# A four-layer graph network: x by dst gathered in the edges' own order, a third sort, the dense pass moved beside the row gather

### What is the reference?

```python
edge_index = jnp.stack([src, dst])
x = ln(x + L0(x, edge_index, edge_attr_16))   # segment_sum over src of MLP([x[dst], edge_attr_16])
x = ln(x + L1(x, edge_index))                 # attention over the edges of each src, 4 heads; messages from x[dst]
x = ln(x + L2(x, src, dst, edge_weight))      # segment_sum over src of x[dst] * edge_weight, times a matrix
x = ln(x + L3(x, edge_attr_32, edge_index))   # segment_sum over dst of relu(x[src] + edge_attr_32), then an MLP
# L3's last step: out = relu(MLP((1 + eps) * x + agg))
```

### What does the change do?

- GpSimd starts with 200 indirect transfers that fetch x by dst in the edges' own order straight into the attribute rows, which grow from 50 to 81 values; attN is stored in eight pieces. The sorted gather then brings x by dst along, ScalarE copies it out, and the separate sorted gather of x by dst is gone.
- A third sort, on VectorE between the two others, ranks the edges, so that the dst sort needs no gathered rows.
- The dense pass leaves the front of the kernel. It runs after the third layer, interleaved by the new `FILL` with the fourth layer's row gather; `put(0, ...)` then starts behind both.
- `row4` becomes `row5` with a zeroed last third. The third layer's updates are scattered there instead of to `upd`; the row transfer to DRAM (`to4`) comes ahead of the first `final` and does not wait for them; the layer norm that uses them ("other", 2) comes after the row gather.
- The rows of a block lie together for each partition in DRAM; the mask scan is cut into pieces of 448.

```diff
-ATT = 16 + 32 + 1 + 1
+EG = 8
+ER8 = ER // EG
+XD, A16, A32, AW = 0, F, F + 16, 2 * F + 16
+ATT = AW + 1
 ROW4 = 2 * F
+ROW5 = 3 * F
...
-FILL = (0, 50, 5)
+FILL = (150, 57, 57, 57, 57, 57, 57)
...
             for b in range(NB):
+                step(b % 2, "to_row4", "to4", b)
+            for b in range(NB):
                 step(b % 2, "mlp", "last", 0, b)
                 step(b % 2, "final", "final", 0, b)
-        for b in range(NB):
-            step(b % 2, "ln_rows", "other", L, b)
-            if L == 2:
-                step(b % 2, "to_row4", "to4", b)
+        else:
+            for b in range(NB):
+                step(b % 2, "ln_rows", "other", L, b)
+    before["dense"] = [Count(*now[l]) for l in range(2)]
     for b in range(NB):
...
     for b in range(NB):
+        step(b % 2, "ln", "other", 2, b)
         step(b % 2, "mlp", "last", 1, b)
...
-        row4 = dram("row4", (ROWS, ROW4))
+        row5 = dram("row5", (ROWS, ROW5))
+        thirds = row5.rearrange("n (t f) -> (n t) f", f=F)
...
+            sp.dma_start(nat_dst, dst.rearrange("(p r) -> p r", r=ER)).then_inc(ids_in, 16)
+            sp.wait_ge(keys_set, 1)
+            flat_keys(flat_src, src, src_in)
+            flat_keys(flat_dst, dst, dst_in)
...
-            sp.wait_ge(nat_rows, 4)
-            sp.dma_start(attN.rearrange("(p r) w -> p (r w)", r=ER), nat_att).then_inc(attn_out, 16)
...
             for b in range(NB):
-                sp.dma_start(upd.rearrange("(b p r) w -> b p (r w)", b=NB, p=P)[b], RI[0][:, :]).then_inc(zeroed, 16)
+                sp.dma_start(upd.rearrange("(b p r) w -> b p (r w)", b=NB, p=P)[b], zeros).then_inc(zeroed, 16)
+                sp.dma_start(row5.rearrange("(b p r) w -> b p (r w)", b=NB, p=P)[b].rearrange("p (t q) -> p t q", t=3),
+                             zeros.rearrange("p (t q) -> p t q", t=1).to_broadcast([P, 3, W])).then_inc(zeroed, 16)
...
-            for b in range(NB):
-                sp.wait_ge(ga[b % 2], 16 * C * KB * (uses(b) + 1))
-                sp.dma_start(rows128(attS, b), kview(att_buf[b % 2])).then_inc(atts_out[b % 2], 16)
+            sp.wait_ge(nat_rows, 3)
+            for i in range(EG):
+                sp.wait_ge(ax[i], 16 * ER8)
+                sp.dma_start(attN.rearrange("(p r) w -> p (r w)", r=ER)[:, i * ER8 * ATT:(i + 1) * ER8 * ATT],
+                             nat_att[:, i * ER8 * ATT:(i + 1) * ER8 * ATT]).then_inc(attn_out, 16)
             after_sort(1, 2)
             masks_out(1)
             after_list(0, 3)
...
+                    sp.wait_ge(act_n[(NB - 1) % 2], before["msg", 2, NB - 1].act + 1)
+                    for b in range(NB):
...
+                        edge_rows(b)
                         sp.wait_ge(act_n[b % 2], before["to4", b].act + 2)
...
-                        if b + 2 < NB:
-                            sp.wait_ge(pe_n[b % 2], before["other", L, b].pe + 1)
-                            sp.dma_start(kview(RI[b % 2][:, :]), rows128(upd, b + 2)).then_inc(ld_n[b % 2], 16)
+                        sp.dma_start(row5.rearrange("(p m) w -> p m w", p=P)[:, b * KB * C:(b + 1) * KB * C, 0:ROW4],
+                                     r4_buf[b % 2].rearrange("p (m w) -> p m w", w=ROW4)).then_inc(r4_out[b % 2], 16)
...
-
-            pool.wait_ge(attn_out, 16)
+            pool.wait_ge(ids_in, 16)
+            for r in range(ER):
+                gather(nat_att[:, r * ATT + XD:r * ATT + XD + F], x, nat_dst, r, ax[r // ER8])
...
+            pool.wait_ge(attn_out, 16 * EG)
             pool.wait_ge(idx_rdy, 1)
             for b in range(NB):
                 if b >= 2:
                     pool.wait_ge(atts_out[b % 2], 16 * uses(b))
-                    pool.wait_ge(dcol, b - 1)
+                    pool.wait_ge(d_rows, b - 1)
...
-            pool.wait_ge(dcol, NB + 1)
             for b in range(NB):
                 for i, m in tiles(b):
-                    gather(D[:, b * W + i * F:b * W + (i + 1) * F], x, dG, m, gx[1])
-            for b in range(NB):
-                for i, m in tiles(b):
-                    gather(T2[:, b * W + i * F:b * W + (i + 1) * F], x, sG, m, gx[0])
+                    gather(S[:, b * W + i * F:b * W + (i + 1) * F], x, sG, m, gx)
...
-                pool.wait_ge(table_out, L + 1)
                 nb = C * NT // BG
+                to, at_ = (thirds, home3) if L == 2 else (upd, home)
                 if L == 0:
...
+                pool.wait_ge(table_out, L + 1)
...
-                                scatter(upd, home, (i - 2) * BG + m, G[(i - 2) % 4][:, m * F:(m + 1) * F], ss[i - 2])
+                                scatter(to, at_, (i - 2) * BG + m, G[(i - 2) % 4][:, m * F:(m + 1) * F], ss[i - 2])
...
-            for l in range(DL):
-                pool.wait_ge(dst_[l], 16 * dense_blocks(l))
-            put(0, final_s, sU, range(EARLY))
             for b in range(2):
                 pool.wait_ge(r4_out[b], 16 * uses(NB + 1 - b))
             for b in range(NB):
                 if b >= 2:
-                    pool.wait_ge(act_n[b % 2], before["from4", b - 2].act + 2)
+                    pool.wait_ge(act_n[1], before["from4", b - 2].act + 1)
+                    pool.wait_ge(dve_n[1], before["from4", b - 2].dve + 1)
                 for i, m in tiles(b):
-                    gather(g4_buf[b % 2][:, i * ROW4:(i + 1) * ROW4], row4, jI, m, g4[b % 2])
-            put(0, final_s, sU, range(EARLY, NB))
+                    gather(g4_buf[b % 2][:, i * ROW5:(i + 1) * ROW5], row5, jI, m, g4[b % 2])
+            for l in range(DL):
+                pool.wait_ge(dst_[l], 16 * dense_blocks(l))
+            put(0, final_s, sU, range(NB))
...
+            def dense_some(k):
+
+                if at[0] == 0:
+                    for l in range(2):
+                        wait_pe(l, before["dense"][l].pe)
+                    for i in range(DL):
+                        act.dma_start(dR[i], xrows(x, i)).then_inc(dld[i], 16)
+                for i, n in order[at[0]:at[0] + k]:
+                    dense(i, n)
+                at[0] += k
+
+            for b in range(NB):
+                act.wait_ge(ga[b % 2], 16 * C * KB * (uses(b) + 1))
+                act.dma_start(rows128(attS, b), att_buf[b % 2]).then_inc(atts_out[b % 2], 16)
+                nc.scalar.activation(blk(D, b).rearrange("p (m f) -> p m f", f=F),
+                                     att_buf[b % 2].rearrange("p (m w) -> p m w", w=ATT)[:, :, XD:XD + F], ACT.Copy).then_inc(d_rows, 1)
...
+                dense_some(FILL[b])
+                n = before["from4", b]
+                wait_pe(1, n.pe)
+                act.wait_ge(g4[b % 2], 16 * C * KB * (uses(b) + 1))
+                copy(1, HB[1].rearrange("p (m f) -> p m f", f=F), g4_buf[b % 2].rearrange("p (m w) -> p m w", w=ROW5)[:, :, 0:F])
                 for v, o in enumerate((T1, D)):
-                    wait_pe(l, n.pe + v + 1)
-                    copy(l, blk(o, b), ps[l][v][:, 0:W])
+                    wait_pe(1, n.pe + v + 1)
+                    copy(1, blk(o, b), ps[1][v][:, 0:W])
+            dense_some(len(order))
+            for i in range(ND - DL, ND):
+                dense_store(i)
             for b in range(NB):
+                act_ln(b % 2, before["other", 2, b], zero_c)
                 act_last(1, b)
...
+                dense_some(FILL[b])
+                n = before["from4", b]
+                begin(1, n)
+                pe.wait_ge(act_n[1], n.act + 1)
+                turn_tiles(1, 0, lambda k: HB[1][:, k * P:(k + 1) * P])
+                pe.wait_ge(dve_n[1], n.dve + 1)
+                turn_tiles(1, 1, lambda k: X3[1][:, k * P:(k + 1) * P])
+            dense_some(len(order))
             begin(1, before["sums", 3])
             carries(shf)
             carries(shb)
+            for l in range(DL):
+                pe.wait_ge(dact[l], D_ACT * dense_blocks(l))
+                pe.wait_ge(ddve[l], D_DVE * dense_blocks(l))
...
                 l = b % 2
+                pe_ln(l, before["other", 2, b], blk(D, b))
...
-                v.tensor_tensor_scan(PF[:, :], NS[:, :], NS[:, :], 1.0, ALU.mult, ALU.min)
-                link(v.tensor_tensor_scan(QB[:, ::-1], NE[:, ::-1], NE[:, ::-1], 1.0, ALU.mult, ALU.min))
-
+                h = W // 2
+                for k in range(2 * NB):
+                    a, z = k * h, J - k * h
+                    v.tensor_tensor_scan(PF[:, a:a + h], NS[:, a:a + h], NS[:, a:a + h],
+                                         PF[:, a - 1:a] if k else 1.0, ALU.mult, ALU.min)
+                    link(v.tensor_tensor_scan(QB[:, z - h:z][:, ::-1], NE[:, z - h:z][:, ::-1], NE[:, z - h:z][:, ::-1],
+                                              QB[:, z:z + 1] if k else 1.0, ALU.mult, ALU.min))
...
+            link(v.tensor_copy(tmp, index2[:, 0:SC]))
+            pack(low, tmp, va[:, 0:SC])
+            r = net_sort(1, 15)
+            link(v.tensor_scalar(pay.bitcast(I32), r[:, 0:SC].bitcast(I32), 32767, None, ALU.bitwise_and))
...
```

(164 more changed lines are left out.)

173 lines of the change are left out of this document (72 added, 101 removed).

### What does the profiler show before the change?

The page is one execution under the profiler, slowest core; times in us unless marked ns, Lnnn a source line. Parts: engine busy times, 40 slices in busy tenths (PEclk is TensorE's granted clock), DMA queues, the critical chain, the costliest instruction groups (busy, mean ns, idle before and its releaser), DMA issues.

```text
span 2599.8 us, 13229 instructions
## 1 busy us (share of the span) xinstructions
PE 973.6 (37%) x3762; PEld 586.7 (23%) x3762; DVE 1136.8 (44%) x2057; ACT 514.8 (20%) x889; POOL 1551.8 (60%) x1489
## 2 busy tenths in 40 slices
PE   0126664543151774236375425565610000270000
PEld 0014432322131443123123113333400000140000
DVE  8778887877987335003547103622140000630000
ACT  1016764321020222111001203232300101020000
POOL 0077777777777754730003740477787777877777
PEclk9999997555565887768677857798865555595555
DMA  4214433121111211010001013202521111000000
GB/s 138 101 40 117 118 103 79 45 47 29 21 25 26 70 40 49 12 40 14 19 0 54 13 27 106 55 13 57 151 71 22 25 25 25 12 12 11 11 11 11
DMA packets 140286, 120.04 MB, mean 46 GB/s; under 512 B 30522, under 2 KB 122615, under 8 KB 139831
## 3 DMA queue, kind: packets, MB, share of 16 engines
q1 hardware_dynamic: 79054, 65.53, 8.4%
q0 software_dynamic: 47040, 27.92, 6.2%
q10 hardware_dynamic: 14112, 25.70, 3.0%
HBM read 68.25 MB, written 52.06 MB: 46 GB/s over the span
## 4 chain that ended last, share of the span: by engine, by line
POOL 42%; DVE 19%; issue 16%; PE 14%; DMA 4%; ACT 2%; POOLq 1%; SPq 0%; DVEq 0%; ACTq 0%
POOL out L530 16%; POOL big L520 15%; PE ps L808 9%; POOL edge_rows L525 6%; POOL upd L530 5%; DVE rest L1221 4%; DVE rest L1222 4%; PE ps L908 1%; DMA table<-rows 1%; DMA edge_rows<-attS 1%; PE ps L836 1%; DVE rest L1216 1%; DVE rest L1246 1%; DVE big L1515 1%; PE ps L820 1%
## 5 line engine op out<-in xcount | busy, mean ns | idle before, releaser
L525 POOL DMA_INDIRECT edge_rows<-table,from x147 | 161.6, 1100 | 482.0 <-SPq L465 388.6
L520 POOL DMA_INDIRECT big<-attN,from x196 | 233.6, 1192 | 192.2 <-DVEq L1316 131.1
L530 POOL DMA_INDIRECT out<-rest,src_end x196 | 227.1, 1159 | 64.9 <-issue 59.4
L520 POOL DMA_INDIRECT big<-in_x,src_id x196 | 198.0, 1010 | 62.7 <-issue 62.7
L520 POOL DMA_INDIRECT big<-in_x,dst_id x196 | 195.7, 998 | 66.0 <-issue 63.1
L530 POOL DMA_INDIRECT out<-big,dst_end x196 | 192.5, 982 | 66.1 <-issue 64.7
L520 POOL DMA_INDIRECT big<-row,src_row x196 | 194.4, 992 | 62.8 <-issue 62.8
L1484 DVE SCALAR_TENSOR_TENSOR big<-ps,cols,hid 128x896 f32<-128x896 f32 x42 | 48.3, 1151 | 410.8 <-ACT hid L637 410.8
L1515 DVE TENSOR_TENSOR_SCAN big<-not_start,big 128x896 f32<-128x896 uint8 (+1 forms) x29 | 58.3, 2012 | 276.4 <-ACT big L618 275.7
L530 POOL DMA_INDIRECT upd<-edge_rows,home x147 | 145.5, 990 | 44.8 <-issue 44.8
L820 PE MATMUL ps<-ident,hid 128*128 128x128 f32 (+1 forms) x147 | 29.9, 367 | 335.1 <-ACT res L618 306.6
(11 more groups left out here) (304 smaller groups left out, 2471.8 us busy)
## 6 DMA issues: line engine op xcount, KB each, us to landing
edge_rows<-attS SPq DMA_DIRECT2D x21, 700.0 KB
big<-in_x ACTq DMA_DIRECT2D x49, 256.0 KB, 2.9
out<-big ACTq DMA_DIRECT2D x49, 256.0 KB, 2.1
table<-rows SPq DMA_DIRECT2D x21, 448.0 KB, 3.0
rows<-upd SPq DMA_DIRECT2D x21, 448.0 KB, 4.0
row<-big SPq DMA_DIRECT2D x7, 896.0 KB, 5.1
attS<-big SPq DMA_DIRECT2D x7, 700.0 KB, 3.7
attN<-big SPq DMA_DIRECT2D x1, 4882.8 KB
```

The source lines that it names most:

```text
L520: nc.gpsimd.indirect_dma_start(out=o, out_offset=None, in_=t, in_offset=bass.IndirectOffsetOnAxis(ap=index[:, m:m + 1], axis=0)).then_inc( ...
L525: nc.gpsimd.indirect_dma_start(out=o, out_offset=None, in_=t, in_offset=bass.IndirectOffsetOnAxis(ap=index[:, m:m + 1], axis=0), bounds_ch ...
L530: nc.gpsimd.indirect_dma_start(out=t, out_offset=bass.IndirectOffsetOnAxis(ap=index[:, m:m + 1], axis=0), in_=i, in_offset=None, bounds_ch ...
```

### How long did it take before?

| | |
|---|---|
| median of three runs | 2597.51 us (2589.56 to 2601.56) |
| the profiled execution | 2601.54 us, span 2599.8 us |
| mean granted TensorE clock | 0.716 |
| busy | PE 973.6, DVE 1136.8, ACT 514.8, POOL 1551.8 us |
| chain that ended last, by engine | POOL 42%, DVE 19%, issue 16%, PE 14%, DMA 4% |

### Did it help?

New time over old: 1.0493, so slower.

The kernel after takes 2720.3 us (median of four, 2714.93 to 2739.8) beside 2595.94 us of the kernel before (median of four as well, hence not quite the 2597.51 us of three): 1.0493 times the time, 95% interval 1.0436 to 1.0551, slower by some 124 us. The profiled execution has a span of 2720.1 us beside 2599.8 us.

A forecast was written before the change was run, and what follows sets the result against it. GpSimd's indirect transfers were taken to bound both ends, the layers between being a chain over all engines. Third layer's updates end 1620 + dense's end 475 later + two scatters 524 = 2619 us; predicted 2620, range 2560 to 2680.

The forecast's parts named there:

- The two scatters: Tail, behind dense's last store: two scatters of 262 us follow, 524 us in the sum to the end.
- A dense block: Tail, on VectorE: nine vector operations of about 0.685 us and waits of 0.8, 7.0 us; 49 blocks take 343 us.
- Front gain: Front: first updates near 830 to 860 us instead of 1002.75, a gain of about 165 us.
- The first gather: Front, on GpSimd from about 15 us: 200 transfers at 1.33 us each, 266 us.
- the attribute gather: Front, on GpSimd: the wide gather of attribute rows, put at 262 to 295 us.
- the list loads: Front, last of the terms before the first updates: 17 us.
- Dense's start: Tail: after row transfers, first finals and mask scans on VectorE, dense begins 85 us after the updates end.
- The row transfers: Tail, on VectorE ahead of the first finals: some 55 us.
- The mask scans: Tail, on VectorE behind the first finals and ahead of dense: 26 us.
- Dense with the gathered rows: Tail: 343 us of dense blocks plus about 45 for gathered rows; dense ends some 475 us after the updates.
- These visits: Tail, on VectorE during dense: seven visits to the gathered rows add about 45 us.
- GpSimd as the bound of the front: Opening claim: GpSimd's indirect transfers bound both ends of the kernel; a gather of 196 costs about 261 us when unheld.

### Why was the prediction half right: the side, not the size?

**The main cause.** The kernel became slower, by 124 us, because the change lost more behind the third layer than it won in front. Behind it the dense pass, the 49 blocks that compute what every node has without edges, is 344 us of VectorE's time even where nothing disturbs it. There it holds five of the seven blocks of the row gather and then the first scatter: GpSimd, which before had work from there to the end nearly without a wait, now waits 285 us, and the stretch from the third layer's last scatter to the end grows by 264.7 us. With 3 of the 49 blocks the kernel took 2524.4 us, 196 us less than with all. In front, where the dense pass is gone, the first updates began only 142.6 us earlier (144.4 us at the third layer's last scatter): the first table lies ready at about 751 us, but GpSimd's gathers last until about 859 us.

The place alone is not the cause. With the dense pass put back in front as one piece the kernel took 2732.7 us, as slow as with the pass behind: the first updates began at 1113 us, 362 us after the 751 us at which the first table lies ready without the pass. With the third sort left out as well it took 2641.4 us. So in front it is mainly the added sort that leaves the pass no room; the some 40 us that still separate this run from the kernel before are not explained by any run.

**What held.** The forecast said slower as the likeliest outcome (0.52), for the right reason: gain in front, more than that lost behind the third layer, because the first scatter must wait for the last dense store. How much more it had too small: 23 us net, and 124 came. The two scatters were put at 524 us and took 2720.1 - 2192.1 = 528 us. A dense block was put at 7.0 us; where nothing disturbs it, it takes 7.03 us in the trace after (same operation of successive blocks):

```profile
1956.44 0.69 DVE L1215 TENSOR_TENSOR big<-big,inverse 128x512 f32<-128x512 f32 x1 [0.24 <-ACT inverse L675]
...
1963.47 0.69 DVE L1215 TENSOR_TENSOR big<-big,inverse 128x512 f32<-128x512 f32 x1 [0.24 <-ACT inverse L675]
...
1970.50 0.69 DVE L1215 TENSOR_TENSOR big<-big,inverse 128x512 f32<-128x512 f32 x1 [0.24 <-ACT inverse L675]
```

**Where it failed.** It gave 2620 us with 2560 to 2680, and 2720.3 us came. The path was right; three terms of its sum (gain in front, start of dense, length of dense) were mis-sized, all to the same side.

1. Front gain, put at 165 us, was 144. The first gather was counted as 200 transfers of 1.33 us; one took 1.296 us of issue and 0.31 us of gap, 321 us in all and not 266. That this cost only 21 us of the gain was luck: GpSimd began at 5.8 us and not 15, the attribute gather took 256 us and not 262 to 295, and the list loads, put at 17 us, held the updates for 1.6. The transfers behind the 1.33 us were all of 128 partitions, this gather has 125; with 128 rows in a transfer it took 0.975 us and the kernel 2662.4 us, which lies in the forecast's range. The Trainium skill, DMA: Bandwidth & Descriptors, section "Why a DMA increments its semaphore by 16 and not by 1", says that a transfer runs on the largest number of engines up to 16 that divides the slowest dimension of both its sides, 16 for 128 partitions; for 125 that rule gives 5. How many engines took part no row here shows, and that section does not say what an issue on GpSimd costs, which is what was measured.
2. Dense's start, put at 85 us behind the end of the updates, came 117 us behind (1641.8 to 1758.7). The row transfers took 12.6 us a block and not 8. With the third layer's rows stored whole, and not in pieces of 256 bytes, a block took 10.1 us (the kernel 2708.2 us, not clear of noise); the other half of the excess was seen beside a load of edge rows that runs at the same time, and its cause stays open. The mask scans, cut in pieces, took 31 us and not 26.
3. Dense with the gathered rows, put at 390 us, took 433 us. Seven times VectorE breaks off dense to add up and scan a gathered block. These visits themselves cost what was counted: 14.5 us of scans, 7.6 us of sums and 21.2 us of waiting for ScalarE, 43 us for seven. But the waits of dense's nine operations come to 96 us, 2 us a block and not 0.8 (some 8 us of it are made up, as operations overlap): the rhythm of 7.03 us is lost for about 20 us at the start and again behind a visit, until the three interleaved blocks are in step. From one visit's scan to the next it is 50 to 55 us for 5.7 blocks (40 us) and a visit (6).

21 + 32 + 43 = 96 us, and 100 were missing; the two scatters are the other 4.

**A step that was wrong without harm to the sum.** The forecast began with GpSimd as the bound of the front. Before, the front was VectorE's: the first sort, dense, the dst sort and the join filled it to about 850 us, and GpSimd's gathers lay beside them. GpSimd's timeline in the kernel before, last row fetched by src and first pick of the first updates:

```profile
952.28 0.94 POOL L520 DMA_INDIRECT big<-in_x,src_id  x1 [0.31 <-issue]
1002.75 1.34 POOL L525 DMA_INDIRECT edge_rows<-table,from  x1 [49.52 <-issue]
```

The first updates came 49.5 us after the last gather. With dense in front and the third sort left out, x by dst was fetched from the start and the first updates still began at 1017 us, no earlier than before (1003 us), after GpSimd had waited 48.8 us for the first table. So the gather that the change took out of the sorted order was free there; what shortened the front was that dense left VectorE there, and then GpSimd became the bound, with the first table ready at about 751 us and the updates at 860 us. The third sort, some 97 us of VectorE's time, is hidden in this order (2725.0 us without it) and costs nearly its full length with dense in front (2732.7 us with it, 2641.4 us without).

### What carries over to other kernels?

Before work is moved beside another engine's work, lay both lengths and both starts next to each other: here 343 us of VectorE's work that can begin 117 us late was set beside 262 us of gathers, and everything behind waited for the longer one. An engine's share of a stretch does not say that it bounds it: look at which wait ends last there, and take a removed piece of the other engine as free until that is known. When the moved work shares in-order engines with what it should hide behind, count the disturbance at every change between the two, not only the pieces themselves.

### What did the runs show that was not expected?

An indirect transfer of 125 rows costs GpSimd 1.21 to 1.46 us to issue, one of 128 rows mostly 0.94 to 1.05 us, whatever the load of the 16 transfer engines (at a busy share of 0.68 between 65 and 130 us as at 0.20 between 195 and 250 us of the kernel after one of 125 takes 1.21 and 1.23 us in the mean). Wider rows do not cost more: a transfer of rows of 128 bytes takes 1032 ns, of 324 bytes 994 ns, of 384 bytes 975 ns where only three dense blocks run.

And VectorE can slow GpSimd. GpSimd's timeline in the kernel after, at the first mask scans (VectorE's scans run from 251.39 to 282.45 us):

```profile
250.33 1.22 POOL L529 DMA_INDIRECT big<-in_x,big  x1 [0.30 <-issue]
251.85 1.64 POOL L529 DMA_INDIRECT big<-in_x,big  x1 [0.31 <-issue]
253.80 1.87 POOL L529 DMA_INDIRECT big<-in_x,big  x1 [0.30 <-issue]
255.97 1.93 POOL L529 DMA_INDIRECT big<-in_x,big  x1 [0.30 <-issue]
...
280.50 1.92 POOL L529 DMA_INDIRECT big<-in_x,big  x1 [0.31 <-issue]
282.72 1.26 POOL L529 DMA_INDIRECT big<-in_x,big  x1 [0.30 <-issue]
```

An issue takes 1.92 us while the scans of 8-bit masks run back to back, and 1.2 to 1.3 us on either side, where VectorE works on 32-bit numbers. With the dense pass put back in front VectorE runs dense in these microseconds, and the same transfers take mostly 1.21 us: so the longer time goes with the scans. With 128 rows in each transfer of this gather only every third of them took longer beside the scans, 1.67 for 0.94 us. In the kernel before, where each scan is one piece, one issue lasts nearly as long as the scan (a row of VectorE's timeline, then two of GpSimd's):

```profile
143.90 13.22 DVE L1348 TENSOR_TENSOR_SCAN first_seg<-not_start 128x6272 uint8<-128x6272 uint8 x1
145.03 12.86 POOL L520 DMA_INDIRECT big<-attN,from  x1 [0.30 <-issue]
158.19 12.81 POOL L520 DMA_INDIRECT big<-attN,from  x1 [0.30 <-issue]
```

The second issue falls into the next scan, from 157.05 us on. So the cut of the mask scan into pieces of 448, a side line of the change, shortens such stops: 13 issues of about 1.9 us in place of two of 12.8. Something like it happens to picks at 871.86 us (1.92 us) while VectorE multiplies by 8-bit masks from 871.76 us on. The Trainium skill, Advanced Engine Details and Errata, section "VectorE Performance Modes", says that VectorE's second port to SBUF is shared with GpSimd and that GpSimd's instructions and VectorE's two-port instructions block each other. That VectorE can block GpSimd agrees with these rows; whether these scans are such instructions, and by which port they block, no row here shows.
